# An eight-core token kernel: packs filled straight from SBUF, the second tile split by GpSimd, w1 and w2 loaded first

## What was changed

The parts are no longer stored to DRAM: `load_pack` copies each term of a pack, one side at a time, from the parts in SBUF, 12 transfers for a tile in place of 2 stores and 6 loads. The second tile's split moves from VectorE to GpSimd; VectorE's decay constants (`decayed`), which the position sums on TensorE wait for, move behind all four statistics. w1 and w2 are loaded before the packs of the second and third tiles, their absolute sums stand before the exponentials, their ternary form on GpSimd follows the first 15 maxima, and most high halves fall inside the maxima pass. W2 and A2 get another place in SBUF. Behind the pass the order of VectorE's low halves, some small steps and TensorE's filler products (`busy`) change.

```diff
@@ -50,8 +50,8 @@
...
-HIGH_POOL = ("A1", "A3", "W1", "W3", "B1", "B3", "W2", "A2", "B2")
-LOW_DVE = ("B1", "A1", "A3", "W1", "W3", "W2", "B2", "B3", "A2")
+HIGH_POOL = ("A1", "A3", "W1", "W3", "B1", "B3", "B2", "W2", "A2")
+LOW_DVE = ("B1", "A1", "A3", "W1", "W3", "B3", "W2", "B2", "A2")
...
@@ -87,7 +87,7 @@
...
-SPLITS = {"dve": ((1, 0), (0, 0), (1, 1), (0, 1)), "pool": ((1, 2), (0, 2), (1, 3), (0, 3))}
+SPLITS = {"dve": ((1, 0), (0, 0)), "pool": ((1, 1), (0, 1), (1, 2), (0, 2), (1, 3), (0, 3))}
 MAXIMA_ROWS = slice(6, P, 32)
...
@@ -119,7 +119,6 @@
...
         x, ctx_sb, ident, identb = t["x"], t["ctx"], t["ident"], t["identb"]
-        parts_dram = t["parts_dram"]
         ratio, inverse = t["ratio"], sb("inverse", [P, 64])
...
@@ -146,7 +145,6 @@
...
                     if k == 2:
-                        pe.wait_ge(prep("total"), 1)
                         pe.wait_ge(prep("sums_sb"), 2)
...
@@ -204,15 +202,12 @@
...
-        def load_pack(eng, T, which):
-            eng.wait_ge(sem(f"parts_out{T}"), 32)
+        def load_pack(eng, T, side, which):
+            parts_ready(eng, side, T)
             blanked(eng, T)
-            terms = parts_dram[T]
             for at in which:
                 q, k, apart = TERMS[at]
-                src = bass.AP(terms.tensor, terms[q].offset, [[HEADS * D, 2 * DH], [apart * P * D, 2], [1, HEADS * D]])
-                eng.dma_start(pack[at:P:SLOT, T, :, :, :].rearrange("p k h l -> p k (h l)"), src
-                              ).then_inc(sem(f"pack_in{T}"), 16)
+                eng.dma_start(pack[at:P:SLOT, T, side, :, :], parts[:, T, q + side * apart, :]).then_inc(sem(f"pack_in{T}"), 16)
...
@@ -232,13 +227,9 @@
             def load_values(j):
+                for T in range(j + 1):
+                    sp.wait_ge(sem(f"pack_in{T}"), 2 * 16 * len(TERMS))
                 sp.dma_start(v_in[:, 2 * j:2 * j + 2, :], t["values_dram"][j]).then_inc(sem(f"v_in{j}"), 16)
-
-
-            def store_parts(T, k):
-                parts_ready(sp, k, T)
-                sp.dma_start(parts_dram[T, 3 * k:3 * k + 3].rearrange("t r l -> r t l"), parts[:, T, 3 * k:3 * k + 3, :]
-                             ).then_inc(sem(f"parts_out{T}"), 16)
...
@@ -253,26 +244,20 @@
...
                 load_rows(T)
+            load_pack(sp, 0, 1, range(6))
             load_ones()
-            store_parts(0, 1)
-            store_parts(0, 0)
-            load_pack(sp, 0, range(0, 3))
+            load_pack(sp, 0, 0, range(0, 3))
+            load("w1")
             sp.dma_start(ident[:, :], t["ident_dram"]).then_inc(sem("ident_in"), 16)
-            store_parts(1, 1)
-            store_parts(2, 1)
-            store_parts(1, 0)
-            load_pack(sp, 1, range(3))
-            store_parts(2, 0)
-            load_pack(sp, 1, range(3, 6))
+            for side in (1, 0):
+                load_pack(sp, 1, side, range(6))
+            load("w2")
             load_values(0)
-            load_pack(sp, 2, range(6))
-            for k in (1, 0):
-                store_parts(3, k)
+            for T in (2, 3):
+                for side in (1, 0):
+                    load_pack(sp, T, side, range(6))
             sp.wait_ge(sem("neg_in0"), 16)
-            load("w1")
             load_values(1)
-            load("w2")
-            load_pack(sp, 3, range(6))
             for n in ("Win", "Wout"):
...
@@ -280,17 +265,16 @@
...
             sp.dma_start(t["perm"][:, :, :, :], t["perm_dram"]).then_inc(sem("perm_in"), 16)
-            for n in ("W1", "W3", "B1", "B3", "B2"):
+            load("W1")
+            sp.wait_ge(sem("neg_in1"), 16)
+            for n in ("W3", "B1", "B3", "B2"):
+                load(n)
+            sp.wait_ge(prep("rounded"), 4)
+            for n in ("W2", "A2"):
                 load(n)
...
             sp.dma_start(t["WgT"][:, :, :], t["Wg_dram"]).then_inc(prep("in_last_layer"), 16)
-            sp.wait_ge(sem("s2_head"), PER_TILE)
-            sp.wait_ge(sem("neg_in0"), 32)
-            load("W2")
-            sp.wait_ge(sem("s2_head"), 2 * PER_TILE)
-            sp.wait_ge(sem("neg_in1"), 32)
-            load("A2")
             sp.wait_ge(prep("sums_sb"), 3)
...
@@ -341,28 +325,31 @@
...
             rate(0)
+            rate(1)
+            parts_ready(pool, 0, 0)
+            split_context(pool, 1)
+            split_queries(pool, 1)
+            rate(2)
             split_context(pool, 2)
-            for T in range(1, TILES):
-                rate(T)
             split_queries(pool, 2)
+            rate(3)
+            pool.wait_ge(sem("ident_in"), 16)
+            nc.gpsimd.tensor_scalar(identb[:, :], ident[:, :], 0.0, 1.0, ALU.add, ALU.mult).then_inc(sem("identb"), 1)
             split_context(pool, 3)
             split_queries(pool, 3)
-            pool.wait_ge(sem("ident_in"), 16)
-            nc.gpsimd.tensor_scalar(identb[:, :], ident[:, :], 0.0, 1.0, ALU.add, ALU.mult).then_inc(sem("identb"), 1)
             blank_values()
...
             copy_values(1)
+            t["ternary"](pool, 0)
+            t["ternary"](pool, 1)
             t["constants"](pool)
...
             copy_values(2)
-            t["high_half"](pool, "W1")
-            t["high_half"](pool, "W3")
-            t["ternary"](pool, 0)
-            t["ternary"](pool, 1)
+            for n in HIGH_POOL[2:6]:
+                t["high_half"](pool, n)
             copy_values(3)
-            t["high_half"](pool, "B1")
-            t["high_half"](pool, "B3")
+            pool.wait_ge(sem("s2_head"), 2 * PER_TILE)
             for n in HIGH_POOL[6:]:
...
@@ -392,8 +379,6 @@
...
                 if T == 2:
-                    act.wait_ge(prep("total_ps"), 1)
-                    nc.scalar.copy(t["total"][:, :], s2[:, place, 480:482]).then_inc(prep("total"), 1)
                     act.wait_ge(prep("in_linear"), 64)
...
@@ -405,6 +390,11 @@
...
+            def totals_turned():
+                act.wait_ge(prep("total_ps"), 1)
+                nc.scalar.copy(t["total"][:, :], t["bank"][:, 3, 480:482]).then_inc(prep("total"), 1)
+
+
             def summary_out():
...
@@ -433,15 +423,18 @@
...
             normalize(0)
+            normalize(1)
+            load_pack(act, 0, 0, range(3, 6))
             act.wait_ge(sem("gains_in"), 16)
...
             nc.scalar.activation(t["expd"][:, :], t["g"][:, 5:6], ACT.Exp, scale=-1.0).then_inc(sem("expd"), 1)
-            normalize(1)
-            load_pack(act, 0, range(3, 6))
             normalize(2)
...
             normalize(3)
+            absolute_sum(0)
             copy_maxima(0)
+            absolute_sum(1)
+            totals_turned()
...
@@ -452,8 +445,6 @@
...
                                          s2[:, place_of_head[i] % 3, :], ACT.Exp, scale=SCALE).then_inc(sem("exp_done"), 1)
-                    if i in (11, 18):
-                        absolute_sum((i - 11) // 7)
                     if i == 54:
...
@@ -505,13 +496,11 @@
...
             split_context(dve, 0)
+            statistics(1)
             split_queries(dve, 0)
-            statistics(1)
-            t["decayed"](dve)
-            split_context(dve, 1)
             statistics(2)
             statistics(3)
-            split_queries(dve, 1)
+            t["decayed"](dve)
             dve.wait_ge(sem("tanh"), 1)
...
@@ -566,7 +555,7 @@
...
                     if at == 0:
-                        pe.wait_ge(sem(f"pack_in{T}"), 16 * len(TERMS))
+                        pe.wait_ge(sem(f"pack_in{T}"), 2 * 16 * len(TERMS))
                         if T == 0:
...
@@ -586,10 +575,14 @@
...
                 if T == 2:
-                    pe.wait_ge(prep("wsum"), 2)
-                    nc.tensor.matmul(s2[:, place, 480:482], t["ones"][:, :], t["part"][:, :],
-                                     start=True, stop=True).then_inc(prep("total_ps"), 1)
                     t["sums_in"](s2[:, place, 64:64 + 2 * NB])
+
+
+            def totals():
+                pe.wait_ge(prep("sums_sb"), 1)
+                pe.wait_ge(prep("wsum"), 2)
+                nc.tensor.matmul(t["bank"][:, 3, 480:482], t["ones"][:, :], t["part"][:, :],
+                                 start=True, stop=True).then_inc(prep("total_ps"), 1)
...
@@ -600,7 +593,7 @@
...
                     if k == 0:
-                        pe.wait_ge(prep("sums_sb"), 1)
+                        pe.wait_ge(prep("total"), 1)
                     if g == 0:
...
@@ -617,6 +610,8 @@
...
                         turn_maxima(0)
+                    if n == 0:
+                        totals()
                     if n < PAIRS:
...
@@ -826,8 +821,6 @@
...
             pool.wait_ge(prep("in_" + n), 16 * pieces_of(n))
-            if n in ("W2", "B2", "A2"):
-                pool.wait_ge(prep("rounded"), 4)
             nc.gpsimd.tensor_scalar(t[n + "_hi"], nat[n][:, :, :], 0.0, 1.0, ALU.add, ALU.mult).then_inc(prep("high_pool"), 1)
...
@@ -977,8 +970,8 @@
...
             rate(0, 4)
+            one_hot(0)
             begin_rate(1)
-            one_hot(0)
```

(57 more changed lines are left out.)

## What the kernel has to compute

```python
x = x + tanh(g_xattn[0]) * L0_xattn(layernorm(x), ctx, ctx, gamma)
x = x + tanh(g_ffn[0])   * L0_ffn(layernorm(x), w1, w2)
x = x + tanh(g_xattn[1]) * L1_xattn(layernorm(x), ctx, decay, W_in, b_in, W_out, b_out, gamma, beta)
x = x + tanh(g_ffn[1])   * L1_ffn(layernorm(x), Wg, W1, W2, W3, A1, B1, A2, B2, A3, B3)

# L0_xattn, B = 64, h = 8 heads of 8 rows, L = 256
qk = einsum('bhdq,bhdl->bhql', qh, kh) / sqrt(8)
ret = einsum('bhql,bhdl->bhdq', softmax(qk), vh)
# L0_ffn
wq = clip(round(w / mean(abs(w))), -1, 1) * mean(abs(w))      # w1 (1024, 256), w2 (256, 1024)
xq = clip(round(xn * 127 / max(abs(xn))), -128, 127) * max(abs(xn)) / 127
# L1_xattn: s = sigmoid(decay) * s + x @ W_in.T + b_in, summary = mean(s @ W_out.T + b_out), layernorm(Z + summary)
# L1_ffn, for each of the two chosen experts e
x1, x3 = x @ W1.T + (x @ A1[e].T) @ B1[e].T, x @ W3.T + (x @ A3[e].T) @ B3[e].T
x2 = silu(x1) * x3
out += rw * (x2 @ W2.T + (x2 @ A2[e].T) @ B2[e].T)
```

## Baseline

| | |
|---|---|
| median of 3 runs | 248.03 us (247.96 to 248.03) |
| profiled execution | 248.46 us, span 246.7 us on the slowest core (cores 241.1 to 246.7) |
| busy: TensorE, VectorE, ScalarE, GpSimd | 189.7, 169.7, 105.2, 102.5 us |
| maxima on VectorE (L523, 32 of them) | 37.5 us busy, 14.1 us idle before them |
| exponentials on ScalarE (L453, 64 of them) | 35.2 us busy, 26.1 us idle before them |

### Profiler output for the unedited kernel

One profiled execution on the slowest core, in us unless ns is written; L12 is line 12 of the kernel. 1 busy time (PEld: TensorE's weight loads), 2 busy tenths in 40 slices (PEclk: granted clock), 3 DMA queues, 4 the chain that ended last, 5 costly groups with the idle time before them and its releaser, 6 DMA issues. The chain is left out here.

```text
span 246.7 us, 4374 instructions; the slowest of 8 cores (241.1 to 246.7 us)
## 1 busy us (share of the span) xinstructions
PE 189.7 (77%) x1586; PEld 126.2 (51%) x1586; DVE 169.7 (69%) x383; ACT 105.2 (43%) x216; POOL 102.5 (42%) x149
## 2 busy tenths in 40 slices
PE   0074367647979984975678898789759999999995
PEld 0061122224335321263455677568748778888884
DVE  6879896663688989688876758856935482454661
ACT  8220034965675784490135496306350171423300
POOL 5558720025599841133330336537721004465500
PEclk9999999996599996599768999979986999999999
DMA  5484979999644003000000000000000010000001
GB/s 146 112 231 110 208 174 255 226 355 296 193 151 123 31 11 84 3 0 0 1 0 3 0 4 0 0 3 1 0 3 0 0 45 0 3 1 1 3 0 45
DMA packets 13092, 17.41 MB, mean 71 GB/s; under 512 B 2109, under 2 KB 8830, under 8 KB 13070
## 3 DMA queue, kind: packets, MB, share of 16 engines
q1 hardware_dynamic: 12654, 16.67, 24.8%
q10 hardware_dynamic: 416, 0.46, 0.8%
HBM read 14.89 MB, written 2.16 MB: 69 GB/s over the span
## 5 line engine op out<-in xcount | busy, mean ns | idle before, releaser
L523 DVE TENSOR_REDUCE neg_max<-bank 128x4 f32<-128x1024 f32 x32 | 37.5, 1219 | 14.1 <-PE bank L548 14.0
L453 ACT ACTIVATE probs<-bank 128x512 f32<-128x512 f32 x64 | 35.2, 598 | 26.1 <-PE bank L548 24.2
L1617 PE MATMUL bank<-probs,halves 128*128 128x256 bf16 x336 | 40.3, 276 | 0.0
L548 PE MATMUL bank<-pack 64*128 64x256 bf16 x256 | 28.7, 341 | 11.4 <-DVE neg_max L523 6.0
L1617 PEld LDWEIGHTS bank<-probs,halves 128*128 128x128 bf16 x336 | 33.2, 99 | 4.2
L1617 PE MATMUL bank<-early,halves 128*128 128x256 bf16 x216 | 30.0, 289 | 4.6 <-DVE probs L1209 3.2
L1617 PE MATMUL bank<-first 128*128 128x256 bf16 x252 | 31.3, 287 | 1.3 <-issue 1.3
L1617 PEld LDWEIGHTS bank<-first 128*128 128x128 bf16 x252 | 25.8, 103 | 5.6 <-issue 1.5
L548 PEld LDWEIGHTS bank<-pack 64*128 64x128 bf16 x256 | 10.9, 106 | 34.1 <-DVE neg_max L523 11.6
L609 PE MATMUL bank<-probs,values 128*32 128x256 f32 x256 | 24.3, 461 | 2.9 <-ACT rest_of L430 2.7
L1617 PEld LDWEIGHTS bank<-early,halves 128*128 128x128 bf16 x216 | 20.6, 103 | 11.6 <-DVE probs L1209 5.2
(11 more groups left out here) (220 smaller groups left out, 311.1 us busy)
## 6 DMA issues: line engine op xcount, KB each, us to landing
pack<-parts_scratch SPq DMA_DIRECT2D x21, 128.0 KB, 4.2
first<-in_L_ffn_w_dram SPq DMA_DIRECT2D x8, 256.0 KB, 6.7
first<-in_L_ffn_W_dram SPq DMA_DIRECT2D x8, 224.0 KB, 7.5
spare<-in_L_ffn_B_dram SPq DMA_DIRECT2D x8, 224.0 KB, 9.4
parts_scratch<-early SPq DMA_DIRECT2D x8, 192.0 KB, 3.6
rows<-in_rows_dram SPq DMA_DIRECT2D x4, 256.0 KB, 4.5
pack<-in_L_ffn_W_dram SPq DMA_DIRECT2D x3, 256.0 KB, 3.3
pack<-in_L_ffn_A_dram SPq DMA_DIRECT2D x3, 256.0 KB, 3.5
```

The lines of the kernel that those rows point to most:

```text
L453: nc.scalar.activation(probs[:, i % PROBS, :, :].rearrange("p a q -> p (a q)"), s2[:, place_of_head[i] % 3, :], ACT.Exp, scale=SCALE).then ...
L523: nc.vector.tensor_reduce(neg_max[:, T % 2, :, h, :, 0], s1[:, 2 * (n % 2):2 * (n % 2) + 2, :].rearrange("p b (m l) -> p b m l", m=2), AX. ...
L548: return nc.tensor.matmul(out, pack[rows, T, side, h, k * P:(k + 1) * P], pack[rows, T, 1 - side, h, :], start=True, stop=True)
L1617: last = mm(out, lhs[a], rhs[b], start=start and i == k == 0, stop=stop and 3 * i + k == n - 1, skip_group_check=True)
```

## On the chip

The edit saved 5.4% of the run time.

The changed kernel takes 234.2 us (median of 4 runs, 234.0 to 234.86) where the kernel before took 248.0 us (247.01 to 248.03): a ratio of 0.9457, 95% interval 0.9428 to 0.9487. The profiled execution has a span of 231.9 us on its slowest core (227.0 to 231.9 us). Executions over 1.5% above the fastest of the same kernel are left out of the medians that are compared.

A forecast was written before the change was run, and what follows sets the result against it. The prediction took TensorE to be held at the front by position sums and first pack, and TensorE, ScalarE and VectorE nearly balanced in the pass. Terms summed to -8.3 us, 7.5 taken: 240.5 us, range 236.5 to 246.

The forecast's parts named there:

- the experts "only shift": In the experts, behind the pass and first products: no gain of their own, they merely move in time; size 0.
- The first scores: At the front of TensorE: expected at about 17 us again, with position sums up to a microsecond later; gain 0.
- the direct transfers: At the front: packs skip the trip through DRAM, but the sums start later, so gain 0 there.
- The two absolute sums: In the pass, on ScalarE: two sums of 1.9 us move ahead of the exponentials into idle time, -3.8 us.
- The maxima's transfer: In the pass: the 1.92 us wait for this transfer, queued behind w1, w2 and the last pack, mostly goes, -1.9 us.
- VectorE's low halves: Behind the pass: TensorE's wait for quantised rows goes, -2.6 us; W2 and B2 before the hidden rows cost about +1.5.
- The filler: Ahead of the 24 first expert products, 5.28 us at a low clock: more filler may give back -1.5 us.

## Afterwards

### Why the prediction was right in direction and too small

The change made the kernel 13.8 us faster, 248.0 to 234.2 us, where 7.5 us and at best 11.5 were forecast. No single cause carries it: by medians over the cores TensorE gains 4.5 us up to the last maxima, 5.6 us from there to the first chunk's experts, and 4.4 us in the experts. The forecast's terms for these three parts were 5.7, 2.6 and nothing, with 0.8 us then taken off their sum. The largest cause that one edit showed is the order of two of TensorE's calls inside the experts, 4.4 us.

- **The step that failed: the experts "only shift".** The forecast gave nothing to the experts' code, though the diff moves two of TensorE's calls there: the transposes of the second chunk's normed rows, and their routing product, go behind most of the back products of the first chunk. Before, TensorE stood 2.70 us for these rows on each of the eight cores, and behind the wait its granted clock fell (a mean of 0.83 of full speed over the 20 us from just before its end, on the slowest core): 18 products took 3.24 us there instead of 2.12. With those two calls moved and nothing else, the kernel before fell from 248.0 to 243.6 us. With them put back in the changed kernel, every core waited again, 3.16 us, and the one execution that can be compared was 1.9 us longer. Taken at 4.4 us, it is the largest part of the miss of 6.3 us. The Trainium skill says in "TensorE: Matmul & The Clock Gate", section "What's actually happening", that the throttled state is the default and activity releases it; the trace agrees, for without the wait the clock of that stretch is 1.00.
- **The first scores: forecast at about 17 us again, gain 0.** Right to within a microsecond: 17.4 us before and 17.8 us after, by median. The position sums, held by the decay constants, end there, and the pack's wait is gone; they start 1.8 us later (14.20 instead of 12.36 on the slowest cores), where up to one was expected. But counting nothing for the direct transfers was too simple. With the packs sent through DRAM again, and the rest of the change kept, the kernel took 238.4 us: TensorE waited 1.95 us for the second tile's pack. So with that tile split by GpSimd and w1 loaded ahead of it, the direct transfers save 4.2 us, though the stages up to the second tile's maxima are 0.8 us longer than in the kernel before.
- **The two absolute sums, forecast at -3.8 us.** Right in kind, too large: two useless passes of the same 1.9 us put back between the exponentials cost 2.6 us (236.8 us), so about a third of their time doesn't show.
- **The maxima's transfer, forecast at -1.9 us.** About right for the second tile, as far as known: its wait, 0.5 to 2.4 us on seven of eight cores before, is gone, and its stage lost 3.9 us, of which 2.3 are the absolute sums; it wasn't tried alone. The same wait stands a tile later, though, on three cores instead of two, 2.54 us on the slowest: 16 KB issued at 56.23 us end TensorE's wait only at 65.03, while W3, the B weights and W2 are being loaded.

```profile
56.23 0.56 ACTq L370 DMA_DIRECT2D pack<-neg_rows  x1
...
65.03 0.61 PE L537 MATMUL bank<-pack 64*128 64x256 bf16 x8 [2.54 <-DMA pack<-neg_rows]
```

  The Trainium skill says in "DMA: Bandwidth & Descriptors", section "Issuing engines are not separate DMA queues", that transfers of all issuers run on the same DMA engines and interleave; that ScalarE's own queue did not save this transfer agrees with it.
- **VectorE's low halves, forecast at -2.6 us before and +1.5 us behind the first ternary product.** Both signs were right. Before, six of eight cores waited 2.65 to 3.90 us for the quantised rows, after the change none, and the stage lost 3.0 us. The order of the low halves is one part: with the old one put back, five cores waited again, 0.2 to 2.5 us, VectorE and GpSimd came to the quantised rows 1.5 us later, and the next stage was 1.1 us shorter. B1's high half is another: VectorE stood 1.6 to 2.1 us for it on seven cores before, and on none once GpSimd rounded it ahead of VectorE's last maxima. In all, the kernel with the old order took 235.0 us, 0.8 more than the change, but part of that lies in the first expert products, which were slow on five cores instead of two.
- **The filler (products of no use ahead of the experts), forecast at -1.5 us.** Wrong cause. The stage from the transposes of the first chunk's normed rows to its products with W1 and W3 did lose 2.6 us, and the 24 products fell from 5.28 to 2.78 us, but with the old, smaller filler the kernel took 233.7 us, no more than the changed one. 0.9 us of it is VectorE's new order: its work on the second chunk's statistics moved out from between the turned rows and their low halves, and the wait fell from 1.30 to 0.37 us. The rest is the clock, which stayed up through those products on six of eight cores with either filler; what keeps it up there wasn't isolated.

Left open: besides that clock, how the stage between the last maxima and the first ternary product comes to differ by core (21.7 to 21.9 us at a granted clock of 1.00 on three, 24.6 to 24.9 us at 0.86 on four), and 1.3 us inside the first chunk's experts. There the granted clock was 0.96 on all eight cores before and 1.00 after; low halves and statistics were moved there, which wasn't tried alone.

### What to carry to other kernels

Read the whole diff, stage by stage, against the waits of the trace: a moved call far from what the title names can be the largest term. Where TensorE waits for another engine, look for work already in its list that doesn't need that result and put it in front; the gain is the work that fills the wait and also the slow products behind it, here 2.0 and 1.6 us for a wait of 2.7. And when a load, a split and a transfer are moved together, a piece that ends no wait of the old kernel can still be what the others need, so undo it inside the change before calling it idle.

### What the runs showed of the hardware

- The same program has its clock falls at different places on different cores. In one execution of the changed kernel the stage behind the last maxima took 21.7 to 21.9 us on three cores, at a granted clock of 1.00, and 24.6 to 24.9 us on four, at 0.86. The metric is the slowest core, so removing one place where the clock can fall may gain more than a median stage tells. That isn't shown here: the 4.4 us gained where a stage lost 3.6 have an interval from 3.3.
- A wait doesn't always bring the fall: with the transposes of the second chunk's rows put back ahead of the back products, in an execution of 240.1 us, all eight cores waited 3.16 us, and three of them kept their clock (14.7 us for the stage, at 1.00) while the others took 16.3 to 19.3 us (0.90 to 0.75).
- Behind a wait of 2.7 to 2.8 us ahead of the first chunk's experts, the slow stretch lay on the 24 filler products or on the work behind them. On 40 cores of five kernels, 31 took 4.1 to 4.5 us for the fillers and 7.7 us from the transposes of the normed rows to the products with W1 and W3; nine took 2.79 us and 10.5 to 10.8 us.
- A transfer of one pack term and side inside SBUF, 64 KB, took 2.6 us to land by the median, where the way through DRAM took 3.6 us for a store of 192 KB and then 4.2 us for a load of 128 KB.
